# A fused attention and spline kernel: small row statistics move from VectorE to POOL, whose step is reordered

### What is the reference?

```python
# x (16,512,1024), ctx (16,512,1024), mask (16,512)
x1 = x + tanh(g_xattn) * where(any(mask), softmax(masked(layernorm(x) @ ctx.T / 32)) @ ctx, 0)
# the layer of the second line, with y0 = layernorm(x1) inside it:
y0      = layernorm(x1)
xn      = layernorm(y0) * gamma + beta
tile    = argmax of sign(xn) @ signatures.T, first by cluster of 8 tiles, then by tile (64 tiles)
x_slice = xn[row, 16 * tile : 16 * tile + 16]
mn, mx  = least and greatest x_slice of all rows with the same tile
u       = clip((x_slice - mn) / (mx - mn + 1e-8), 0, 1 - 1e-6)
delta   = spline(tile, u) * output_scale[tile]
out     = x1 + tanh(g_ffn) * (y0 with the slice x_slice's place increased by delta)
```

### Which lines change?

The seven operations of the x1 statistics (`x1_stats`) leave VectorE's gather and are computed by POOL; the fused ones are split into two plain ones there (`SQM`). The product that makes `COEF` and the two operations of the y0 slices (`Y1`, `Y0S`) go to POOL too. POOL's step, which began with the candidates, now has them behind the context's centring and the y0 slices. VectorE takes the reciprocals right after the gather, waits for `coef_ready` before the first readout addition, and waits for `y0s_done` before it overwrites `XS`.

```diff
+            def step(st):                                  # POOL
+                chain.begin(st)
+                if st.number() == 1:
+                    pool.wait_ge(gates_ready, 1)
+                split_context(st)
+                x1_statistics(st)
+                coefficient(st)
+                first_rows(st)
+                centre_context(st)
+                y0_slices_of(st)
+                candidates(st)
+                first_output(st)
+                x_rstd(st)
                 chain.end(st)
...
+            def x1_statistics(st):                         # POOL
+                if st.on(2):
+                    k, b = st.slot(2), st.batch(2)
+                    wait_apart(pool, x1_half, 2 * R * (b + 1), p_apart)
+                    chain.link(nc.gpsimd.tensor_tensor(SM[:, :], OSUM[:, :, 0], OSUM[:, :, 1], ALU.add))
+                    chain.link(nc.gpsimd.tensor_scalar(MEAN[:, k, :], SM[:, :], 1.0 / D, None, ALU.mult))
+                    chain.mark(nc.gpsimd.tensor_tensor(MSQ[:, :], MEAN[:, k, :], MEAN[:, k, :], ALU.mult))
+                    wait_apart(pool, squares, R * (b + 1), p_apart)
+                    chain.link(nc.gpsimd.tensor_scalar(SQM[:, :], SQ[:, :], 1.0 / D, None, ALU.mult))
+                    nc.gpsimd.tensor_tensor(VAR[:, :], SQM[:, :], MSQ[:, :], ALU.subtract).then_inc(var_x1, 1)
+                    wait_apart(pool, var_x1, b + 1, p_apart)
+                    chain.mark(nc.gpsimd.tensor_scalar(WV[:, 0, :], VAR[:, :], EPS, None, ALU.add))
+                    chain.link(nc.gpsimd.tensor_scalar(WV[:, 1, :], VAR[:, :], 1.0 + EPS, EPS * EPS, ALU.mult,
+                                                       ALU.add))
...
+            def coefficient(st):                           # POOL
+                if st.on(1):
+                    b = st.batch(1)
+                    wait_apart(pool, rec_ready, b + 1, p_apart)
+                    if st.after(1, 1):
+                        wait_apart(pool, x1_half, 2 * R * b, p_apart)
+                    nc.gpsimd.tensor_tensor(COEF[:, :], REC[:, :], TGV[:, bass.ds(b, 1)].to_broadcast([P, R]),
+                                            ALU.mult).then_inc(coef_ready, 1)
...
+            def y0_slices_of(st):                          # POOL
+                if st.on(3):
...
+                    wait_apart(pool, gathered, b + 1, p_apart)
+                    chain.link(nc.gpsimd.tensor_tensor(Y1[:, :, :], XS[:, :, :], wide(YS[:, k, :]), ALU.mult))
+                    nc.gpsimd.tensor_tensor(Y0S[:, bass.ds(R * b, R), :], Y1[:, :, :], wide(MEAN[:, k, :]),
+                                            ALU.add).then_inc(y0s_done, 1)
...
-            def coefficient(st):                           # VectorE
+            def reciprocals(st):
                 if st.on(1):
                     dve.wait_ge(exps, R * (st.batch(1) + 1))
-                    chain.link(nc.vector.reciprocal(REC[:, :], SUMS[:, :]))
-                    chain.link(nc.vector.tensor_scalar(COEF[:, :], REC[:, :], TGV[:, bass.ds(st.batch(1), 1)],
-                                                       None, ALU.mult))
+                    nc.vector.reciprocal(REC[:, :], SUMS[:, :]).then_inc(rec_ready, 1)
...
+                    if n == 0:                             # add_readout
+                        dve.wait_ge(coef_ready, st.batch(1) + 1)
...
                     chain.wait()                           # pick_and_gather, its end
+                    if st.after(3, 1):
+                        dve.wait_ge(y0s_done, st.batch(3))
                     nc.vector.tensor_copy(XS[:, :, :], rows[:, :, D - DS:D]).then_inc(gathered, 1)
...
                     dve.wait_ge(gathered, b + 1)           # slices
-                    dve.wait_ge(ys_ready, b + 1)
-                    chain.mark(nc.vector.tensor_tensor(Y1[:, :, :], XS[:, :, :], wide(YS[:, k, :]), ALU.mult))
...
-                    chain.mark(nc.vector.tensor_tensor(Y0S[:, rows, :], Y1[:, :, :], wide(MEAN[:, k, :]), ALU.add))
                     chain.link(nc.vector.tensor_copy(TK[:, rows], LOOK[:, :, 2 * DS]), apart=True)

                     if st.after(3, 1):
                         wait_apart(dve, cand_ready, 2 * b, v_apart)
                     chain.mark(nc.vector.tensor_reduce(V[:, 0, :], XN[:, rows, :], AX_X, ALU.max))
...
                 pick_and_gather(st)                        # VectorE's step
                 if st.static and st.number() == 2:
                     tables()
+                reciprocals(st)
                 low_probs(st)
                 if not last_at(st, 2):
                     last_row(st)
                 x_stats(st, 0)
-                coefficient(st)
                 slices(st)
                 add_readout(st, 0)
```

More of the change, by code:

```diff
@@ L204, in build_kernel @@
         SM = sb("SM", [P, R], F32)
+        SQM = sb("SQM", [P, R], F32)
         MSQ = sb("MSQ", [P, R], F32)
@@ L353, in build_kernel @@
         var_x1 = sem("var_x1")
-        ys_ready = sem("ys_ready")
         factors = sem("factors")
@@ L366, in build_kernel @@
         ran = sem("ran")
+        coef_ready = sem("coef_ready")
+        rec_ready = sem("rec_ready")
+        y0s_done = sem("y0s_done")
         v_chain = sem("v_chain")
@@ L531, in _ @@
                 nc.gpsimd.memset(BITS[:, n:n + 1], bit).then_inc(consts, 1)
-            chain = Chain(pool, p_chain, {0: 1, 2: 6, 4: 3}, NB, 0, p_apart, always_apart=True)
+            chain = Chain(pool, p_chain, {0: 1, 2: 13, 3: 1, 4: 3}, NB, 0, p_apart, always_apart=True)
             with pool.If(general_flag(pool)):
@@ L540, in _, with split_context @@
                 pool.wait_ge(g_again, 48)
+                pool.wait_ge(no_readout, 1)
             with pool.Else():
                 pool.wait_ge(flag_ready, 1)
[L544 to L548, removed]
+            def split_context(st):
+                if st.on(1):
+                    context = CTX[:, st.slot(1), :]
+                    if st.after(1, 1):
+                        wait_apart(pool, o_full, 2 * R * st.batch(1), p_apart)
+                    nc.gpsimd.tensor_scalar(CTXH[:, :], context, 1.0, 0.0, ALU.mult, ALU.add).then_inc(ctx_high, 1)
+                    wait_apart(pool, ctx_high, st.batch(1) + 1, p_apart)
+                    nc.gpsimd.tensor_tensor(CTXL[:, :], context, CTXH[:, :].bitcast(F32),
+                                            ALU.subtract).then_inc(ctx_low, 1)
@@ new lines, in x1_statistics @@
+            def x1_statistics(st):
[12 more added lines that the diff above has]
+                                                       ALU.add))
+                    chain.link(nc.gpsimd.tensor_tensor(RR[:, :, :].rearrange("p a i -> p (a i)"),
+                                                       WV[:, :, :].rearrange("p a i -> p (a i)"),
+                                                       HALFNEG[:, :], ALU.pow))
+                    chain.mark(nc.gpsimd.tensor_tensor(MR[:, :], RR[:, 1, :], MEAN[:, k, :], ALU.mult))
+                    chain.link(nc.gpsimd.tensor_scalar(YA[:, :], RR[:, 0, :], TG2[:, 0:1], 1.0, ALU.mult, ALU.add))
+                    nc.gpsimd.tensor_scalar(NMR[:, :], MR[:, :], -1.0, 0.0, ALU.mult, ALU.add).then_inc(factors, 1)
@@ new lines, in coefficient, with first_rows @@
+            def coefficient(st):
+                if st.on(1):
+                    b = st.batch(1)
+                    wait_apart(pool, rec_ready, b + 1, p_apart)
+                    if st.after(1, 1):
+                        wait_apart(pool, x1_half, 2 * R * b, p_apart)
+                    nc.gpsimd.tensor_tensor(COEF[:, :], REC[:, :], TGV[:, bass.ds(b, 1)].to_broadcast([P, R]),
+                                            ALU.mult).then_inc(coef_ready, 1)
+            def first_rows(st):
+                if st.on(2):
+                    if needs_gathered(st):
+                        wait_apart(pool, gathered, st.batch(2), p_apart)
+                    wait_apart(pool, factors, st.batch(2) + 1, p_apart)
+                    for i in range(R - 2):
+                        nc.gpsimd.tensor_scalar(normed_rows(st, 2)[:, i, :], X1[:, st.slot(2), i, :],
+                                                RR[:, 1, i:i + 1], NMR[:, i:i + 1], ALU.mult,
+                                                ALU.add).then_inc(normed, 1)
@@ new lines, in centre_context, with wide @@
+            def centre_context(st):
+                if st.on(-1):
+                    wait_apart(pool, ctx_mean, st.batch(-1) + 1, p_apart)
+                    if st.after(-1, 1):
+                        wait_apart(pool, bank_free, bank(st.previous(), "ctx1")[1], p_apart)
+                    nc.gpsimd.tensor_scalar(CC[:, :], CTX[:, st.slot(-1), :], 1.0, NMC[:, 0:1], ALU.mult,
+                                            ALU.add).then_inc(centred, 1)
+            def y0_slices_of(st):
+                if st.on(3):
+                    k, b = st.slot(3), st.batch(3)
+                    def wide(values):
```

(34 more changed lines are left out.)

### What does the profiler show before the change?

The page is one execution under the profiler, slowest core; times in us unless marked ns, Lnnn a source line. Parts: engine busy times, 40 slices in busy tenths (PEclk is TensorE's granted clock), DMA queues, the critical chain, the costliest instruction groups (busy, mean ns, idle before and its releaser), DMA issues.

```text
span 660.4 us, 9377 instructions
## 1 busy us (share of the span) xinstructions
PE 486.9 (74%) x2856; PEld 322.4 (49%) x2856; DVE 516.6 (78%) x1194; ACT 367.3 (56%) x691; POOL 413.1 (63%) x469
## 2 busy tenths in 40 slices
PE   2997989797988979797979798979746744657000
PEld 2663747565564747474747475747534522222000
DVE  3369898988999897979797989888997686999400
ACT  2666779585867767575857594848452720133000
POOL 2308565766668685848584868584757831377774
PEclk9999999897989888889888897979875765788655
DMA  8503336243434343333424262521203110000000
GB/s 304 189 1 159 143 161 268 110 181 129 160 128 160 130 159 143 144 142 146 178 111 175 113 241 106 208 83 67 101 28 128 66 62 1 2 6 6 7 7 5
DMA packets 19764, 76.88 MB, mean 116 GB/s; under 512 B 6256, under 2 KB 7424, under 8 KB 17664
## 3 DMA queue, kind: packets, MB, share of 16 engines
q1 hardware_dynamic: 17376, 75.73, 29.1%
q0 software_dynamic: 2048, 0.53, 0.4%
q10 hardware_dynamic: 288, 0.00, 0.0%
HBM read 42.17 MB, written 34.08 MB: 115 GB/s over the span
## 4 chain that ended last, share of the span: by engine, by line
PE 34%; DVE 24%; issue 22%; POOL 13%; ACT 5%; DMA 1%; ACTq 0%; POOLq 0%; DVEq 0%
PE PS L887 11%; POOL out_dram L629 10%; PE PS L947 5%; DVE WV L1266 4%; PE PS L948 4%; PE PS L949 4%; DVE XH L1319 3%; ACT JUNK L730 3%; POOL XH L589 2%; PE PS L875 2%; DVE X L1240 2%; PE PS L905 2%; DVE MSQ L1255 2%; PE PS L926 1%; DVE MX L1203 1%
## 5 line engine op out<-in xcount | busy, mean ns | idle before, releaser
L666 ACT ACTIVATE SG<-PS,GB 128x512 f16<-128x512 f32 x128 | 99.2, 778 | 91.0 <-PE PS L887 90.8
L875 PE MATMUL PS<-XT,CT 128*128 128x512 f32 x256 | 131.3, 606 | 1.2 <-ACT XT L666 0.2
L1240 DVE SCALAR_TENSOR_TENSOR X<-PS,COEF,X 128x512 f32<-128x512 f32 x128 | 93.4, 741 | 48.3 <-PE PS L949 48.2
L887 PE MATMUL PS<-IDENT,XH 128*128 128x128 f32 x480 | 89.7, 320 | 26.1 <-POOL XH L589 22.1
L947 PE MATMUL PS<-CTXH,PTH 128*128 128x512 f32 x128 | 71.5, 559 | 39.4 <-DVE PTL L1222 36.3
L887 PEld LDWEIGHTS PS<-IDENT,XH 128*128 128x128 f32 x480 | 70.1, 166 | 50.8 <-issue 35.5
L1319 DVE COPY_PREDICATED XH<-KBITS,XH 128x1024 f32<-128x1024 int32 (+3 forms) x180 | 89.8, 556 | 1.5 <-DVE XH L1319 0.7
L629 POOL DMA_INDIRECT out_dram<-X,IDX x64 | 64.6, 1010 | 40.6 <-DVE X L1503 21.4
L1334 DVE BATCH_NORM_STATS2 ST<-X 128x6 f32<-128x512 f32 x128 | 81.6, 681 | 5.5 <-DMA X<-in_x_dram 5.5
L612 POOL TENSOR_SCALAR X<-X,YA,YC 128x1024 f32<-128x1024 f32 x64 | 79.4, 1257 | 4.8 <-POOL YC L603 4.8
L666 ACT ACTIVATE XT<-PS 128x512 f32<-128x512 f32 x128 | 74.0, 600 | 13.2 <-PE PS L864 11.4
(11 more groups left out here) (172 smaller groups left out, 973.3 us busy)
## 6 DMA issues: line engine op xcount, KB each, us to landing
X<-in_x_dram SPq DMA_DIRECT2D x16, 2048.0 KB, 8.3
out_dram<-X SPq DMA_DIRECT2D x64, 512.0 KB, 2.9
CTX<-in_ctx_dram SPq DMA_DIRECT2D x16, 512.0 KB, 3.8
out_dram<-X,IDX POOLq DMA_INDIRECT x64, 2.1
SLOPE<-L_ffn_spline_slopes_dram SPq DMA_DIRECT2D x1, 64.0 KB, 4.7
XN<-_L_ffn_spline_bases_dram SPq DMA_DIRECT2D x1, 64.0 KB, 2.2
XN<-L_ffn_spline_slopes_dram SPq DMA_DIRECT2D x1, 64.0 KB, 2.2
G<-in_g_xattn_dram ACTq DMA_DIRECT2D x1, 0.5 KB, 2.9
```

The lines of the kernel that those rows point to most:

```text
L666: nc.scalar.activation(out, source, function, **more).then_inc(bank_free, 1)
L875: mm = nc.tensor.matmul(SC, CT[:, c, :], XT[:, c % 4, :], start=(c == 0), stop=(c == NC - 1))
L887: last = nc.tensor.transpose(dst[:, i * P:(i + 1) * P], normed_rows(st, 2)[:, i, c * P:(c + 1) * P], IDENT[:, :])
L1240: nc.vector.scalar_tensor_tensor(X1[:, k, i, cols], OB[n % 2], COEF[:, i:i + 1], X[:, k, i, cols], ALU.mult, ALU.add, accum_out=OSUM[:, i, ...
```

### What were the times without the change?

| | before |
|---|---|
| median of the runs | 656.48 us |
| the profiled execution's own time | 662.16 us |
| its span | 660.4 us |
| mean granted clock of TensorE | 0.841 of full speed |
| TensorE matmul busy | 486.9 us (74%) |
| VectorE busy | 516.6 us (78%) |
| ScalarE busy | 367.3 us (56%) |
| POOL busy | 413.1 us (63%) |

### What was predicted before the run?

No engine alone sets the step of about 32 us: TensorE, VectorE and POOL hand the work round. A step growing 0.7 to 1.5 us, over some 14 steps, adds 14 us: 670 us, from 640 to 690.

### Faster or slower?

Change in run time: +7.0%.

The changed kernel takes 700.69 us (median of four runs, 697.46 to 704.12) against 657.03 us for the kernel before (four runs, 652.23 to 662.07): the ratio is 1.070, with a 95% interval of 1.064 to 1.076. Ratios leave out disturbed executions, so a ratio here need not be that of the two medians beside it.

The account below looks back on a forecast made before the run.

Parts of the forecast that it names:

- the reordered candidates become a wait of VectorE, and with it of TensorE: At V: slices wait for POOL's late candidates, delaying the first readout addition from 312.92 to near 314.5, and TensorE's third readout.
- taking the statistics from VectorE lets its gather end earlier: VectorE's gather: without the x1 statistics between its copies, one held 2.32 us, it shortens by an estimated 4 us.
- the first transposes of the normed rows come 2.5 us earlier: TensorE's first transposes of the normed rows, which waited 1.90 us for POOL, start some 2.5 us earlier.
- The sum on POOL: POOL's file to the candidates' end: 7.9, 7.7, 3 for statistics and coefficient, 0.9 for slices; 19.5 us, ending near 314.1.
- a step grows by 0.7 to 1.5 us: Each step: TensorE's wait for the first addition loses what the earlier transposes win, and adds 0.7 to 1.5 us.
- the clock can add a microsecond or return one: TensorE's clock, low after the present wait, can add or return another microsecond.
- The way to the other side: POOL's moved operations run shorter, candidates end two microseconds earlier, addition before 312.9, about 640 us; faster by over 2%: 0.24.

### Why was the prediction wrong?

The forecast was 670 us, from 640 to 690, slower by a wait that it named; the kernel took 700.69 us, 44 us more than before. The main cause of the 44 us is one wait that the new order makes. VectorE may write `V` for a batch only when POOL has added up the candidates of the batch before; the candidates now stand at the end of a single file on POOL; and the first readout addition, on which TensorE's third readout waits, stands behind `V`. With three copies of `V`, and POOL's order and work as changed, the kernel took 649.95 us instead of 700.69. With three copies in the kernel before, nothing changed (655.85 us).

- **That the reordered candidates become a wait of VectorE, and with it of TensorE: right.** VectorE waits 72.3 us at `V` in all, 5.34 us in the step whose rows were read, and TensorE 50.2 us at the readout for the addition.
- **That taking the statistics from VectorE lets its gather end earlier: it ends earlier, but by half as much, and the order did it.** The prediction took some 4 us off the gather. From the end of `RX`, the last operation of POOL's step, to the end of the gather's last copy it took 12.6 us before and 10.6 us after. With the order changed and nothing moved it was 10.9 us; with the statistics moved and the candidates first it was 12.5 us. That copy in the four kernels, in this order:

```profile
306.95 0.22 DVE L1325 COPY XS<-XH 128x64 f32<-128x64 f32 x1
320.98 0.20 DVE L1345 COPY XS<-XH 128x64 f32<-128x64 f32 x1
315.84 0.22 DVE L1326 COPY XS<-XH 128x64 f32<-128x64 f32 x1
324.56 0.20 DVE L1345 COPY XS<-XH 128x64 f32<-128x64 f32 x1
```

  `RX` ends at 294.54, 310.55, 305.20 and 312.30 there. So taking the statistics away gave next to nothing by itself; what helped is the order, with which POOL's subtraction of the context, no longer behind the candidates, ends before VectorE's wide copies begin. The 2.32 us stall of a four-column operation did not leave VectorE but moved to the cast of the maxima, which now takes 1.89 us and ends with that subtraction.
- **That the first transposes of the normed rows come 2.5 us earlier: too large, 0.9 us in the steps read.** They start 15.25 us after the end of `RX`; before it was 16.1 us.
- **The sum on POOL, 19.5 us from the start of its file to the end of the candidates: too small by 0.9 us.** It took 20.4 us (310.63 to 331.07). The term that was too small is the price of the moved statistics, put at 0.20 us each from POOL's other operations on 128x4. Two of them took 1.29 and 1.01 us, because they run beside VectorE's wide predicated copies; the seven, which stand for six of VectorE because one is split, took 4.7 us (314.19 to 318.89), not the 2.6 or so that the prediction allows. With the candidates first, where they fall behind the widest copies, the same two took 0.28 and 0.22 us in the mean. The context's subtraction, 2.36 us where it had been 3.24, gave some of it back.
- **That a step grows by 0.7 to 1.5 us: too small by more than half, and the step of the argument that failed.** The prediction's own two times for the first addition, 312.92 and about 314.5, are 1.6 us apart; it then priced the step below that delay, and gives no row for the difference. Measured, the addition came 2.56 us later in its step (20.94 us after the end of `RX` against 18.38), in the mean of twelve steps 2.2 us (20.67 against 18.47), and nothing was taken off: the mean of these steps went from 31.47 to 34.07 us, by 2.6 us and by 31 us in all. The profiled spans differ by 36 us and the medians by 44; the profile of the kernel before was taken of an execution 5 us longer than its median.
- **That the clock can add a microsecond or return one: within that bound, some 0.4 us a step at most behind the first addition.** TensorE falls to the lower of its two levels, 1.2 of 2.4 GHz, after the wait for the normed rows in both kernels. In four-microsecond stretches the share of full speed, last but two in each line of the busy times by stage, was this before and after:

```profile
310.00:314.00 4.00, 3.32 (x13) 2.26 (x13) 3.68 (x11) 1.16 (x2) 3.52 (x7) 0.63 0.00 0
314.00:318.00 4.00, 4.00 (x20) 3.17 (x20) 2.30 (x6) 2.30 (x4) 3.66 (x4) 0.52 0.77 308
318.00:322.00 4.00, 4.00 (x40) 3.62 (x39) 3.04 (x7) 2.97 (x5) 0.00 (x0) 1.00 0.54 216
```

```profile
326.00:330.00 4.00, 2.85 (x17) 1.75 (x15) 0.00 (x0) 1.56 (x2) 3.27 (x7) 0.60 0.00 0
330.00:334.00 4.00, 1.70 (x5) 1.32 (x6) 2.78 (x8) 1.05 (x2) 3.52 (x8) 0.50 0.00 0
334.00:338.00 4.00, 4.00 (x25) 3.44 (x24) 2.36 (x7) 1.64 (x5) 3.07 (x3) 0.62 0.91 368
```

  The slow stretch is longer after, but TensorE idles through part of it. The same view over twelve steps, each from the first addition to the end of the next `RX`, gives what the clock goes with: before, this stretch took 11.6 to 11.8 us in the four steps with a granted clock of 0.95 or more there, and 13.3 to 14.5 us in the seven at 0.76 to 0.82; after, it took 13.0 to 13.6 us in every step, at 0.75 to 0.79. Its mean went from 13.04 to 13.43 us, so not more than 0.4 of the 2.6 us fall to this part. No run changed the clock alone.
- **The way to the other side, moved operations that run shorter with VectorE off POOL's back:** the moved statistics ran longer than priced, and the candidates ended 0.9 us later than the sum, not two earlier. What makes the change faster is another thing, a `V` with three copies: with it the same moves gave a ratio to the kernel before of 0.978, 0.970 to 0.985.

Two more runs say what the wait is made of. The late candidates alone, with no operation moved between engines, took 680.40 us, 24 more than before, and 639.94 us with three copies of `V`. The moved operations with the candidates first took 697.49 us: there `V` waits for nothing, and TensorE waits 61.9 us for the normed rows, which the longer file on POOL makes late. So the order costs by way of `V`, and the moves without it by way of the normed rows, both through POOL's single file, and their costs do not add: 24 and 41 us apart, 44 together.

### What carries over to other kernels?

When an engine's step is reordered, go through what each of its steps sets free for other engines, not only what it delivers: a buffer with one copy ties its next writer to the place of its last reader, and a wait that was always long over becomes the one that sets the step. If the addition that follows is on the round that all engines share, its delay comes back in every step, here 2.2 of the 2.6 us that a step grew, and the transposes that became earlier took nothing off it. A second or third copy of a buffer of a few columns can then be worth more than the work that was moved.

### What did the runs show of the hardware?

A small operation of POOL can last as long as the VectorE copy beside it. Mean times over most of the steps, by line and shape (count, busy us, mean ns, idle before), in the changed kernel:

```profile
L568 POOL TENSOR_SCALAR SQM<-SQ 128x4 f32<-128x4 f32 x13 | 16.7, 1284 | 0.0
...
L569 POOL TENSOR_TENSOR VAR<-SQM,MSQ 128x4 f32<-128x4 f32 x12 | 12.0, 1001 | 2.2 <-POOL SQM L568 2.2
```

and in the kernel with the candidates first on POOL, where the same two operations fall behind VectorE's widest copies:

```profile
L568 POOL TENSOR_SCALAR SQM<-SQ 128x4 f32<-128x4 f32 x12 | 3.4, 280 | 0.0
...
L569 POOL TENSOR_TENSOR VAR<-SQM,MSQ 128x4 f32<-128x4 f32 x12 | 2.7, 224 | 2.2 <-POOL SQM L568 2.2
```

The first VectorE copy of 1024 columns in the changed kernel runs from 315.08 to 316.41, and the operation on `SQ` beside it from 315.16 to 316.45: four columns take as long as the copy. It goes the other way too: with the candidates first POOL's subtraction of 1024 columns falls on the copies and takes 3.17 us in the mean instead of 2.37, and VectorE's copies of 1024 columns take 2.03 us instead of 1.32, those of 512 columns 1.62 instead of 0.73. The Trainium skill's "GPSIMD Engine Reference" (section 1, Specifications) has POOL's memory interfaces shared with VectorE, with contention where VectorE reads two tensors from SBUF or runs in its two-port mode; the traces agree, with 1.28 against 0.28 us for the same four columns.

I had also not expected so much from the order itself: with three copies of `V`, the late candidates made the kernel before faster by 2.3% (ratio 0.968 to 0.986). Over twelve steps of its trace the first addition came 17.2 us after the end of `RX`, against 18.5 in the kernel before, with the gather ending 1.7 us earlier; and the stretch from there to the next `RX` took 12.2 us against 13.0, with five steps in which the granted clock stayed at 1.00 (10.8 to 11.2 us each). Which of the two brings the other was not tested.
